# Scales of a ternary weight from a product with ones instead of from row sums, in a fused feed-forward and attention kernel

### Which function is being tuned?

```python
def ternary_linear(x, w, group_size=128):
    wb = w.astype(bfloat16)
    wg = wb.reshape(-1, group_size)
    scale = clip(mean(abs(wg), axis=-1, keepdims=True), 1e-08, None)
    q = clip(round(wg / scale), -1.0, 1.0)
    return x @ (q * scale).reshape(wb.shape).T

xn = layernorm(x)
# s: attention; w_qkv (3072 x 2048) and w_proj (2048 x 2048) are ternary
qkv = ternary_linear(xn, w_qkv)
q, k = rotary(rms_norm(q)), rotary(rms_norm(k))
y = causal_attention(q * gain, k, v)          # 16 heads, 4 for k and v
s = ternary_linear(rms_norm(y), w_proj)
# f: feed-forward with int8 weights, 8192 inner columns
h = silu((xn @ w_gate) * s_gate) * ((xn @ w_up) * s_up)
f = (h @ w_down) * s_down
out = x + s * silu(f)
```

### What does the change do?

The row path goes: the two inputs in row layout, their casts to scr_wb, the loads RW, the row sums, the transposed scales in scr_s and the broadcast loads SBB. Instead ScalarE takes |w| of a unit of the turned weight (128 inputs by 512 outputs), TensorE multiplies it by a 128 x 128 matrix of ones into a bank of the other set, which gives the sums in all partitions at once, and ScalarE copies them, divided by 128, to SBB; VectorE clamps and goes on as before. A unit is prepared in the group ahead of the one in which VectorE takes it, and the ternary result is written over the loaded weight. Units run in every second group from group 7. Of the quarters of x, two buffers are left of four, and their place in ScalarE's program changes. In the stage of k, v and q the loop of VectorE is written anew (rotation, then the subtraction of a later piece), and q's stores have four buffers instead of two. In scr_wd the seven sums of a pair now lie side by side for each partition, so a store writes pieces of 7 KB where it wrote 1 KB, and a load reads pieces of 1 KB where it read 8 KB.

```diff
-ROWS, ELEMS, QTRS = ([[] for _ in range(NG)] for _ in range(3))
-_r = _e = _x = 0
+ELEMS, QTRS = ([[] for _ in range(NG)] for _ in range(2))
+_e = _x = 0
 for _n in range(7, NG):
-    _gate = GROUPS[_n][1] == 0
-    _k = (6 if _n < 13 else 2) if _gate else (2 if _n < 13 else (2 if GROUPS[_n][2] == 0 else 1))
-    while _k and _r < NU:
-        ROWS[_n].append(_r)
-        _r += 1
-        _k -= 1
-    _k = 0 if _n < 13 or GROUPS[_n][2] == 0 else 3
-    while _k and _e < NU and 16 * (min(_e + 2, NU - 1) // 16 + 1) <= _r:
-        ELEMS[_n].append(_e)
-        _e += 1
-        _k -= 1
-    _k = 2 if _gate else 3
+    if GROUPS[_n][2] == 1 and _e < NU:
+        ELEMS[_n] = list(range(_e, min(_e + 3, NU)))
+        _e += 3
+    _k = 2 if GROUPS[_n][1] == 0 else 3
     while _k and _x < NX:
         QTRS[_n].append(_x)
         _x += 1
         _k -= 1
-assert _r == _e == NU and _x == NX
+assert _e >= NU and _x == NX
+PREP = ELEMS[1:] + [[]]
...
-    scr_wd = scratch("scr_wd", [2, 7, 128, 32, 512], BF16)
+    scr_wd = scratch("scr_wd", [2, 128, 32, 7, 512], BF16)
...
-        RW = [at(f"RW{i}", 195584 + 1024 * i, [128, 512], BF16) for i in range(2)]
-        WTB = [at(f"WTB{i}", 197632 + 1024 * i, [128, 512], BF16) for i in range(2)]
-        SBB = [at(f"SBB{i}", 199680 + 1024 * i, [128, 512], BF16) for i in range(2)]
-        U1 = [at(f"U1{i}", 201728 + 1024 * i, [128, 512], BF16) for i in range(2)]
-        XH = [at(f"XH{i}", (203776, 205824, 180224, 182272)[i], [128, 512], F32) for i in range(4)]
+        WTB = [at(f"WTB{i}", 195584 + 1024 * i, [128, 512], BF16) for i in range(6)]
+        AW = [at(f"AW{i}", 201728 + 1024 * i, [128, 512], BF16) for i in range(3)]
+        SBB = [at(f"SBB{i}", 204800 + 1024 * i, [128, 512], BF16) for i in range(3)]
+        XH = [at(f"XH{i}", 180224 + 2048 * i, [128, 512], F32) for i in range(2)]
...
-        QST = [at(f"QST{i}", 156928 + 1024 * i, [128, 4, 128], BF16) for i in range(2)]
+        QST = [at(f"QST{i}", 156928 + 1024 * i, [128, 4, 128], BF16) for i in range(4)]
...
                 e.dma_start(XB[i % 2][:], x_own[128 * t:128 * (t + 1), :]).then_inc(n_x[i % 2], 16)
-            sp_row(e, 0)
-            sp_row(e, 1)
...
             for n in range(NG):
                 pair, mat, tb, q, _ = GROUPS[n]
-                if n == ESTART:
-                    sp_elem(e, 0)
-                    sp_elem(e, 1)
-                for u in ROWS[n]:
-                    e.wait_ge(f_rn, u + 1)
-                    if u % 8 == 7:
-
-                        j = u // 8
-                        e.wait_ge(f_st, j + 1)
-                        for x in range(8):
-                            e.dma_start(scr_s[:, 256 * j + 128 * (x % 2) + 32 * (x // 2):][:, 0:32],
-                                        SCT[16 * x:16 * x + 16, :]).then_inc(f_ss, 16)
-                    if u + 2 < NU:
-                        sp_row(e, u + 2)
                 for u in ELEMS[n]:
+
                     e.wait_ge(f_tn, u + 1)
+                    if u >= 3:
+                        e.wait_ge(f_ts[u % 3], 16 * (u // 3))
+                    if u + 3 < NU:
+                        sp_elem(e, u + 3)
                     e.dma_start(scr_wt[:, u % 16, 512 * (u // 16):512 * (u // 16 + 1)],
-                                U1[u % 2][:]).then_inc(f_ts[u % 2], 16)
-                    if u + 2 < NU:
-                        sp_elem(e, u + 2)
+                                WTB[u % 6][:]).then_inc(f_ts[u % 3], 16)
...
+                if n == 5:
+                    for u in range(3):
+                        sp_elem(e, u)
...
-        def sp_row(e, u):
-            j = u // 8
-            if u >= 2:
-                e.wait_ge(f_rn, u - 1)
-            if u % 8 < 2:
-                e.wait_ge(f_rp[j % 4], 16 * (j // 4 + 1))
-            e.dma_start(RW[u % 2][:], scr_wb[128 * (u // 4):128 * (u // 4 + 1), 512 * (u % 4):512 * (u % 4 + 1)]
-                        ).then_inc(f_rw[u % 2], 16)
-
         def sp_elem(e, u):
             c, k = u // 16, u % 16
-            if u >= 2:
-                e.wait_ge(f_tn, u - 1)
-            if k < 2:
+            if u < 3 or k == 0:
                 e.wait_ge(f_wp[c % 2], 16 * (c // 2 + 1))
-                e.wait_ge(f_ss, 128 * (2 * c + 2))
-            e.dma_start(WTB[u % 2][:], scr_wtb[c, 128 * k:128 * (k + 1), :]).then_inc(f_wt[u % 2], 16)
-            e.dma_start(SBB[u % 2][:], scr_s[k, 512 * c:512 * (c + 1)].unsqueeze(0).broadcast_to([128, 512])
-                        ).then_inc(f_sb[u % 2], 16)
+            e.dma_start(WTB[u % 6][:], scr_wtb[c, 128 * k:128 * (k + 1), :]).then_inc(f_wt[u % 3], 16)
...
-                return scr_wd[dq, PROD[pr][1], :, 8 * (c % 4):8 * (c % 4) + 8, :]
+                return scr_wd[dq, :, 8 * (c % 4):8 * (c % 4) + 8, PROD[pr][1], :]
...
-                if 2 <= l < 22:
-                    j = l - 2
-                    if j >= 4:
-                        e.wait_ge(f_rp[j % 4], 16 * (j // 4))
-                    src = w_qkv[256 * j:256 * (j + 1), :] if j < 12 else w_proj[256 * (j - 12):256 * (j - 11), :]
-                    e.dma_start(scr_wb[256 * j:256 * (j + 1), :], src).then_inc(f_rp[j % 4], 16)
-                if l >= 4 and l % 5 == 4 and l // 5 < 10:
+                if l % 5 == 2 and l // 5 < 10:
...
                     e.wait_ge(d_c, i + 1)
-                    e.dma_start(scr_wd[i % 2, :, :, i // 2, :].rearrange("c p d -> p c d"),
-                                wd[:]).then_inc(d_s[i % 3], 16)
+                    e.dma_start(scr_wd[i % 2, :, i // 2], wd[:]).then_inc(d_s[i % 3], 16)
...
-        def dve_row(v, u):
-
-            rt, qu = u // 4, u % 4
-            o = 16 * (rt % 2) + 4 * qu
-            j = u // 8
-            v.wait_ge(f_rw[u % 2], 16 * (u // 2 + 1))
-            if j >= 1 and u % 8 == 0:
-                v.wait_ge(f_rg, j)
-            v.tensor_reduce(gs[:, o:o + 4], RW[u % 2][:].rearrange("p (a b) -> p a b", b=128),
-                            axis=AXX, op=ALU.add, apply_absolute_value=True).then_inc(f_rn, 1)
-            if u % 8 == 7:
-                if j >= 1:
-                    v.wait_ge(f_st, j)
-                v.wait_ge(f_rn, u + 1)
-                v.tensor_scalar(SCL[:], gs[:], 1.0 / 128.0, BF16_1EM8, ALU.mult, ALU.max).then_inc(f_rg, 1)
-                if j >= 1:
-                    v.wait_ge(f_ss, 128 * j)
-                v.wait_ge(f_rg, j + 1)
-                v.transpose(SCT[:], SCL[:]).then_inc(f_st, 1)
-
         def dve_elem(v, u):
-            wt, sb, u1 = WTB[u % 2], SBB[u % 2], U1[u % 2]
-            v.wait_ge(f_wt[u % 2], 16 * (u // 2 + 1))
-            v.wait_ge(f_sb[u % 2], 16 * (u // 2 + 1))
-            if u >= 2:
-                v.wait_ge(f_ts[u % 2], 16 * (u // 2))
-            v.scalar_tensor_tensor(u1[:], sb[:], THR, wt[:], ALU.mult, ALU.is_lt)
+
+            wt, aw, sb = WTB[u % 6], AW[u % 3], SBB[u % 3]
+            v.wait_ge(f_sc, u + 1)
+            v.tensor_scalar(sb[:], sb[:], BF16_1EM8, None, ALU.max).then_inc(f_t1, 1)
+            v.wait_ge(f_t1, 3 * u + 1)
+            v.scalar_tensor_tensor(aw[:], sb[:], THR, wt[:], ALU.mult, ALU.is_lt)
             v.scalar_tensor_tensor(wt[:], sb[:], -THR, wt[:], ALU.mult, ALU.is_gt).then_inc(f_t1, 1)
-            v.wait_ge(f_t1, 2 * u + 1)
-            v.tensor_tensor(u1[:], u1[:], wt[:], ALU.subtract).then_inc(f_t1, 1)
-            v.wait_ge(f_t1, 2 * u + 2)
-            v.tensor_tensor(u1[:], u1[:], sb[:], ALU.mult).then_inc(f_tn, 1)
+            v.wait_ge(f_t1, 3 * u + 2)
+            v.tensor_tensor(aw[:], aw[:], wt[:], ALU.subtract).then_inc(f_t1, 1)
+            v.wait_ge(f_t1, 3 * u + 3)
+            v.tensor_tensor(wt[:], aw[:], sb[:], ALU.mult).then_inc(f_tn, 1)
...
-                for u in ROWS[n]:
-                    dve_row(v, u)
                 for u in ELEMS[n][0:1]:
                     dve_elem(v, u)
...
         def dve_kvq(v):
             v.wait_ge(f_m, 7 * NG)
+            dve_sub(v, 4)
             for t in range(80):
-                if t + 4 < 80:
-                    dve_sub(v, t + 4)
                 if t < 64:
                     dve_rope(v, t, 2 * t, t, None)
                 else:
                     for g in range(4):
                         c = 4 * (t - 64) + g
                         dve_rope(v, 64 + c, 128 + c, t, g)
+                if t + 5 < 80:
+                    dve_sub(v, t + 5)
 
...
         def act_quarter(s, u):
 
             t = u // 4
-            x = XH[u % 4]
+            x = XH[u % 2]
             if u >= 1:
                 s.wait_ge(x_s, u)
-            if u + 3 < NX:
-                act_qload(s, u + 3)
-            s.wait_ge(x_l[u % 4], 16 * (u // 4 + 1))
+            if u + 1 < NX:
+                act_qload(s, u + 1)
+            s.wait_ge(x_l[u % 2], 16 * (u // 2 + 1))
...
+        def unit_bank(n, u):
+
+            return bank(4 * ((n + 1) % 2) + (1, 0, 3)[u % 3])
+
+        def act_abs(s, u):
+            s.wait_ge(f_wt[u % 3], 16 * (u // 3 + 1))
+            if u >= 3:
```

(106 more changed lines are left out.)

### Where does the old version spend its time?

One profiled execution on the slowest core, in us unless ns is written; L12 is line 12 of the kernel. 1 busy time (PEld: TensorE's weight loads), 2 busy tenths in 40 slices (PEclk: granted clock), 3 DMA queues, 4 the chain that ended last, 5 costly groups with the idle time before them and its releaser, 6 DMA issues.

```text
span 5040.2 us, 73874 instructions; the slowest of 8 cores (4926.0 to 5040.2 us)
## 1 busy us (share of the span) xinstructions
PE 4358.1 (86%) x20352; PEld 1968.2 (39%) x20352; DVE 3520.0 (70%) x4815; ACT 2397.0 (48%) x4543; POOL 1598.4 (32%) x1435
## 2 busy tenths in 40 slices
PE   4576767898788999787887889999999999999999
PEld 2232323343333444333343334444444444444344
DVE  4545656787677777544557877788887778888855
ACT  4233323343333431122333457776776777677732
POOL 3322323343334444565666401003101200310032
PEclk9888888999999999888999999999999999999999
DMA  5677776766666544599999633325334322433376
GB/s 182 137 167 165 166 159 171 196 180 172 175 182 185 182 149 152 171 301 299 289 286 283 192 108 124 110 107 164 128 126 149 124 107 109 163 128 117 114 262 212
DMA packets 362205, 868.66 MB, mean 172 GB/s; under 512 B 40656, under 2 KB 227024, under 8 KB 313552
## 3 DMA queue, kind: packets, MB, share of 16 engines
q1 hardware_dynamic: 276240, 555.61, 34.9%
q0 software_dynamic: 48704, 241.20, 18.3%
q10 hardware_dynamic: 36864, 67.13, 5.1%
HBM read 646.53 MB, written 247.67 MB: 177 GB/s over the span
## 4 chain that ended last, share of the span: by engine, by line
PE 46%; DMA 20%; DVE 16%; issue 7%; SPq 5%; ACT 2%; DVEq 2%; POOL 2%; ACTq 0%; POOLq 0%
PE ps L1450 11%; PE ps L1472 6%; PE ps L1511 6%; DMA MB<-scr_mn 5%; PE ps L1556 4%; DMA SBB<-scr_s 4%; PE ps L1398 3%; DMA scr_h<-HX 3%; PE ps L1361 3%; PE ps L1364 2%; PE ps L1403 2%; DMA TB<-rope_k 2%; PE ps L1382 2%; DMA HC<-scr_h 2%; SPq L421 2%
## 5 line engine op out<-in xcount | busy, mean ns | idle before, releaser
L1280 ACT ACTIVATE P<-ps,nshift 128x1024 bf16<-128x1024 f32 x960 | 1061.0, 1112 | 406.4 <-PE ps L1511 361.3
L1012 DVE TENSOR_TENSOR DN<-DN,P 128x1024 f32<-128x1024 f32 x840 | 1029.2, 1225 | 205.0 <-ACT P L1280 168.0
L1450 PE MATMUL ps<-BC,HC 128*128 128x512 bf16 x3584 | 950.7, 380 | 23.3 <-DMA HC<-scr_h 23.3
L724 POOL TENSOR_TENSOR P<-P,mask 128x128 bf16<-128x128 bf16 x256 | 139.8, 566 | 1543.9 <-ACT P L1284 1410.0
L1511 PE MATMUL ps<-QB,KT 128*128 128x512 bf16 x1920 | 573.0, 380 | 9.4 <-DMA QB<-scr_q 6.3
L1472 PE MATMUL ps<-P,VT 128*128 128x512 bf16 x1920 | 571.5, 379 | 1.6 <-DVE YO L998 1.6
L1398 PE MATMUL ps<-A,W 128*128 128x512 bf16 x1024 | 278.8, 421 | 292.6 <-DVE U L865 292.6
L1450 PEld LDWEIGHTS ps<-BC,HC 128*128 128x128 bf16 x3584 | 348.1, 98 | 433.7 <-issue 31.6
L645 POOL TENSOR_TENSOR WX<-W 128x1024 bf16<-128x1024 bf16 x70 | 148.2, 2117 | 712.6 <-DVE U L806 605.7
L1165 ACT ACTIVATE G<-ps,sgc 128x512 f32<-128x512 f32 x64 | 44.0, 687 | 629.4 <-DVE U L891 629.4
L1361 PE MATMUL ps<-A,W 128*128 128x512 bf16 x1024 | 254.3, 393 | 68.7 <-DVE ps L910 34.7
(11 more groups left out here) (199 smaller groups left out, 7633.5 us busy)
## 6 DMA issues: line engine op xcount, KB each, us to landing
BC<-scr_wd SPq DMA_DIRECT2D x112, 1024.0 KB, 6.7
PX<-xt SPq DMA_DIRECT2D x80, 1024.0 KB, 18.2
XH<-xb ACTq DMA_DIRECT2D x256, 256.0 KB, 5.0
scr_wd<-WD POOLq DMA_DIRECT2D x64, 896.0 KB, 13.6
HC<-scr_h SPq DMA_DIRECT2D x56, 1024.0 KB, 13.2
scr_h<-HX SPq DMA_DIRECT2D x64, 640.0 KB, 5.8
W<-w_gate POOLq DMA_DIRECT2D x35, 1024.0 KB, 6.9
W<-w_up POOLq DMA_DIRECT2D x35, 1024.0 KB, 7.0
```

What stands on the lines that cost most here:

```text
L1012: v.tensor_tensor(dn[:], dn[:], P[j % 6][:], ALU.add).then_inc(v_acc, 1)
L1280: s.activation(P[j % 6][:], wide, AF.Exp, bias=bias).then_inc(a_exp, 1)
L1450: op = t.matmul(bank(6 + gi % 2), HC[ch % 5][:, k % 8, 128 * ts:128 * (ts + 1)], BC[cw % 5][:, k % 8, :], start=(k == 0), stop=(k == 31))
```

### How long did it take before?

| What | Value |
| --- | --- |
| median time | 5022.33 us |
| profiled execution, its own time | 5041.77 us |
| span of its slowest core (core 0) | 5040.2 us |
| spans of the eight cores | 4926.0 to 5040.2 us |
| TensorE busy over the span | 4358.1 us (86%) |
| VectorE, ScalarE, GpSimd busy | 70%, 48%, 32% |
| chain that ended last: TensorE, DMA, VectorE | 46%, 20%, 16% |
| a load of scr_wd (1 MB), issue to landing, median | 6.7 us |
| a store to scr_wd (0.9 MB), the same | 13.6 us |
| a quarter of x (256 KB), the same | 5.0 us |

### Did it help?

Change in run time: -4.7%.

The changed kernel takes 0.9533 of the time of the kernel before (95% interval 0.9482 to 0.9585): by the interval some 210 to 260 us less of 5022.

The account below looks back on a forecast made before the run. The prediction took VectorE's order, not TensorE's work, to set the feed-forward's pace. Its terms, 300 - 10 - 50 + 10, gave 250 us less and a forecast of 4775 us, range 4690 to 4880.

Parts of the forecast that it names:

- the stage of k, v and q: From 2100 to 2720 us: longer pieces for w_down's sums and four query buffers may give 25 us together.
- the later groups: Feed-forward: the 22 later groups that carry units were to lose about 10 us.
- waits, not work: Feed-forward: VectorE's order sets the pace; it stands waiting for broadcast scales (147 us) and row loads (67 us).
- 12.8 us for a group: Feed-forward: a group was to take 12.8 us where 16.4 stood, 300 us less over 84 groups.
- 50 us for new waits: Feed-forward: 50 us given back, as ScalarE is in a unit's ring and x's quarters have two buffers, not four.
- the strongest way to slower: Feed-forward: ScalarE delivers S late, some 106 groups lose 3.4 us more each, about 5130 us; slower had chance 0.04.
- the loads of scr_wd: Shorter pieces of w_down's sums on their way back were to cost some 15 us under TensorE.
- the moved rotation: Stage of k, v and q: it leaves VectorE's sequence as it was, so zero.

### Why was the prediction right, and which of its terms were not?

The prediction was a gain of 250 us, mostly in the feed-forward stage; the kernel gained 4.67% (interval 4.15 to 5.18%), some 235 us, which is also what the profiles give by the means over cores. The direction and the mechanism held. That the total came so near is in part luck, as four terms were off and nearly cancelled. By the means, the groups that run beside casts (7 to 91 of the 128, a group being 56 products of TensorE) gained 186 us where 250 were expected, and the later groups lost 11 where 10 were. The stage of k, v and q gained 48 where 25 were expected; attention and output lost 3 where 15 were. The start up to group 7 gained 16 and stood in no term: with the 20 casts put back into the changed kernel it took 251 us instead of 220.

**The main cause.** The change is faster because the small transfers of the row path are gone (the loads of weight rows and of broadcast scales, the stores of scales), and with them the casts that ran beside them (GpSimd's copies of the weight from DRAM to DRAM, into bf16). VectorE took its work in a fixed order, so a late row load or a late broadcast of scales made it late with U, the sum that each group's next products wait for, and TensorE waited 264 us for U; in the changed kernel it is 32. With those loads and the scale stores taken out of the kernel before, and every row sum and every cast left in, the time fell by 2.9% (interval 2.3 to 3.5%), about 146 us, and the wait for U was 168 us. With 16 of the 20 row casts taken out and the small transfers left in, it fell by 2.3% (2.0 to 2.6%), about 116 us; groups 7 to 39 went from 18.2 to 15.2 us. In groups 7 to 91 the two gained 138 and 90 us by the means, together more than the 186 us of the change, which has neither. The difference is about what the change's own way costs: in the 22 later groups beside which units (pieces of 128 x 512 of the turned weight) still run it cost 11 us, half a microsecond each, which over 85 groups makes some 42 us (an estimate). No run left out both and added nothing, so how far they overlap is not shown.

**What a cast costs depends on the kernel around it.** In groups 7 to 39 taking out 16 casts was worth 95 us beside the row path; without the row path all 20 put back cost 46 us there, and about 40 us in all, with overlapping intervals. That it depends on what waits behind a cast fits this, and was not varied by itself.

**A part of the gain is the clock.** TensorE's granted clock was 0.89 from 235 to 1610 us of the kernel before, where it was busy for 1069 of 1375 us, and 0.96 in the like stretch of the changed one (1088 of 1205). A product took 0.228 us in the first, 0.222 in the second and 0.217 at a clock of 1.00; so some 50 us of the first stretch and 25 us of the second went to slower products (an estimate from busy time and number of products).

**Right: waits, not work.** The prediction said that VectorE's order sets the pace and that it stands waiting for loads. With each row sum cut from 0.68 to 0.18 us, and all else left, the time was 0.9996 of before (0.9957 to 1.0034). The 80 us of busy time saved on VectorE, which stood idle for loads, changed nothing that could be measured.

**Wrong size: 12.8 us for a group.** The prediction took 12.3 us as the length of a group without the row path, added 0.5 for the new work, and so expected 12.8 where 16.4 stood. The 12.3 us came from the stretch from 1610 to 1978 us, taken as the stage without row sums. That stretch was free of row sums, but the last cast of the turned weight had been issued at 1578 us, so it was free of casts as well, and ten of those stay in the changed kernel. Its groups 7 to 91 took 14.1 us, every tenth one 22 to 30 us. With eight of the ten casts taken out these groups took 12.9 us: the estimate was right for a kernel without casts, and the eight casts that were overlooked cost 98 us on core 0 (83 by the means; one execution, on another chip).

**Wrong as a separate term: 50 us for new waits.** ScalarE's part in a unit (|w| ahead of the product with ones, then the scales) and the two buffers for x's quarters (loads of 256 KB that ScalarE takes in order) were given a cost of their own, and a late S, ScalarE's copy of a group's first sum, was named as the strongest way to slower. With the eight casts gone, the wait for the copy S vanished and the one for |w| fell from 41 to 5 us, and 12.9 us a group is 0.1 us above the estimate that left them out. The mechanism exists (TensorE waited 45 us for S, in five groups), but a cast has to set it off: in one, a quarter's load took 21 us to land, ScalarE could not make S, and TensorE stood for 12.1 us. With eight of the casts gone the longest such load took 6.2 us.

**Too small: the stage of k, v and q.** 25 us were put down for the layout of scr_wd (the sums of w_down, kept in DRAM) and the query buffers; by the means the rotations of k gained 25 us and the q part 23. With the layout alone in the kernel before the time fell by 0.6% (0.1 to 1.2%); the rotations of k took 541 us in the mean, where 564 stood before and 539 in the changed kernel, and those of q 267, where it was 282 and 262. The rest of q fits ScalarE's wait for a query buffer, 45.9 us before and 0.7 in the changed kernel, and 28 to 38 with the layout alone; but the buffers were not run alone.

**Too dark: the loads of scr_wd.** A cost of 15 us was put down for loads in pieces of 1 KB. They did become a little slower: the median from issue to landing was 5.8 to 6.7 us on the eight cores before, 6.7 to 7.1 with the layout alone and 6.6 to 7.3 in the changed kernel. Attention and output took 2035 us in the mean before and 2038 in both others, where the cores differ by up to 22 us; core 0 alone, 7 us faster, misleads here.

**Right: the moved rotation.** It leaves VectorE's sequence of instructions as it was; from its last units of the ternary step on, the two programs have the same instructions in the same order.

**Why a cast holds the others.** That it does is shown: with eight casts gone, the longest store of HX (640 KB of h) in the stretch from 215 to 1420 us took 5.9 us to land instead of 26.9, the longest load of a unit 6.5 instead of 20.6. How it does is only argued. In the changed kernel's 465 to 500 us one cast of the turned weight and a load of weights moved 224 packets on GpSimd's queue in 54.6% of the 16 engines' time, and the quarters 845 packets on ScalarE's in 20.4% (queue, packets, MB, share):

```profile
q0 software_dynamic: 224, 3.15, 54.6%
q10 hardware_dynamic: 845, 1.55, 20.4%
q1 hardware_dynamic: 1504, 1.44, 12.2%
```

That is 1.4 us for a packet of the first queue and 0.13 us for one of the second (share x 16 x 35 us by packets). If an engine gives the queues turns, a packet each, the cast gets ten times the time of a quarter in each round. The Trainium skill states such turns in DMA: Bandwidth & Descriptors, section Queues, rings and completion order: each engine goes round the queues that have work and changes only after a whole packet. The numbers fit that, but no run here varied the size of a packet, and whether the profile's packets (14 KB in the mean on the first queue, 1.8 KB on the second) are those that the page means is not shown.

**Open.** Whether the small loads came late because they landed late behind a cast or because SyncE, issuing in order, was held up by its own waits for the row sums, 234 us in the kernel before; the run without them took away both. How much the four query buffers give alone. Why cores of one execution differ: the long groups at the casts took 22 to 30 us on core 0 of the changed kernel and 17 to 30 over cores 0 to 3. These differences are as large as the one between the changed kernel's groups 40 to 91 (13.8 to 14.1 us by core) and those of the kernel with the row casts put back (13.6 to 14.0), so nothing is to be read from that.

### What carries over to other kernels?

A stretch that serves as the price of "without X" must be searched for everything else that stops there too; here the last cast of the turned weight was issued 32 us ahead of the stretch, so the casts had stopped with the row sums. A large transfer in the background costs by the loads behind it on which an in-order engine waits, and here the same casts cost twice as much in one kernel as in the other. More buffers for those loads, an earlier issue, or a large transfer cut up are what one would try next; none was run here. Half a microsecond less work in each of 160 row sums on an engine that waits was worth nothing; transfers removed from in front of it were worth 146 us. And a stage should be read on several cores: three readings of one core alone (the q part, the loads of scr_wd, attention) came out differently in the mean.

### What was not expected of the hardware?

- Beside a cast of 2 MB (21.8 us from issue to landing in the window shown) and a load of weights of 1 MB, a store of 640 KB took 25.6 us where the median is 4.6, and a load of 256 KB 21 us where it is 3.7. With eight of the ten casts gone the longest ones took 5.9 and 6.2 us.
- Stores in pieces of 7 KB in place of 1 KB landed in 10.5 to 11.1 us (medians of the cores) for 12.2 to 13.6, beside loads that filled the engines, and took GpSimd 0.58 us to issue for 0.98; loads in pieces of 1 KB in place of 8 KB were slower by about a tenth (6.6 to 7.3 us for 5.8 to 6.7).
- After a wait of 12.1 us TensorE's granted clock was 0.50 for the next products, eight of which took 3.57 us for 1.89.
